# The order of the values' and the maxima's matmuls in four more steps of each attention batch

**Profile.** One profiled execution on the slowest core, in us unless ns is written; L12 is line 12 of the kernel. 1 busy time (PEld: TensorE's weight loads), 2 busy tenths in 40 slices (PEclk: granted clock), 3 DMA queues, 4 the chain that ended last, 5 costly groups with the idle time before them and its releaser, 6 DMA issues.

```text
span 1110.7 us, 19016 instructions
## 1 busy us (share of the span) xinstructions
PE 1023.2 (92%) x5518; PEld 665.4 (60%) x5520; DVE 419.5 (38%) x1039; ACT 349.2 (31%) x643; POOL 296.8 (27%) x387
## 2 busy tenths in 40 slices
PE   8889999999999878149999999999999999999995
PEld 6556666667665447126666666666666666666663
DVE  5667776777676334861111111111111111111110
ACT  2345555454554522041222222222222222222221
POOL 3011101101020000212334334343343343433432
PEclk9999999999999989559999999999999999999999
DMA  6153313132030015913675676676656767657433
GB/s 206 53 141 92 78 54 73 50 81 65 30 73 2 2 51 213 363 29 106 155 224 125 184 207 185 192 212 175 187 147 166 202 189 194 198 156 223 73 69 58
DMA packets 51513, 146.65 MB, mean 132 GB/s; under 512 B 9616, under 2 KB 18960, under 8 KB 47120
## 3 DMA queue, kind: packets, MB, share of 16 engines
q1 hardware_dynamic: 33840, 103.37, 27.9%
q0 software_dynamic: 17632, 42.74, 19.9%
HBM read 100.73 MB, written 29.36 MB: 117 GB/s over the span
## 4 chain that ended last, share of the span: by engine, by line
PE 53%; DMA 1%; issue 0%; ACT 0%; POOL 0%; DVE 0%; POOLq 0%; ACTq 0%
PE y_ps L1434 18%; PE g_ps L1417 15%; PE u_ps L1417 15%; PE xt_ps L1410 3%; PE at_ps L1426 2%; DMA out_x<-yb,yidx 1%; DMA xg<-xd,gidx 0%; ACT yb L1353 0%; POOL out_x L1321 0%; ACT xT L1342 0%; ACT sg L1346 0%; DVE a L1388 0%; DVE a L1389 0%; POOL gidx L1304 0%; POOLq L1319 0%
## 5 line engine op out<-in xcount | busy, mean ns | idle before, releaser
L1434 PE MATMUL y_ps<-W,aT 128*128 x468 | 213.9, 593 | 0.8 <-DVE aT L1375 0.8
L1321 POOL DMA_INDIRECT out_x<-yb,yidx x78 | 125.3, 1606 | 294.4 <-DMA out_x<-yb,yidx 127.8
L357 ACT ACTIVATE pt<-stp 128x512 f32<-128x512 f32 x256 | 139.2, 597 | 152.9 <-PE stp L646 152.3
L1417 PE MATMUL g_ps<-W,xT 128*128 x624 | 183.2, 437 | 0.9 <-ACT xT L1342 0.9
L1417 PE MATMUL u_ps<-W,xT 128*128 x624 | 181.3, 433 | 0.0
L476 DVE TENSOR_REDUCE mx<-s 128x2 f32<-128x512 f32 x256 | 163.0, 681 | 42.3 <-PE s L632 41.5
L1417 PEld LDWEIGHTS u_ps<-W,xT 128*128 128x128 f32 x624 | 119.1, 191 | 49.9 <-issue 0.8
L1388 DVE TENSOR_TENSOR a<-u_ps,sg 128x192 f32<-128x192 f32 x78 | 27.9, 357 | 291.3 <-ACT sg L1346 291.3
L1417 PEld LDWEIGHTS g_ps<-W,xT 128*128 128x128 f32 x624 | 113.5, 192 | 39.0 <-issue 2.5
L1346 ACT ACTIVATE sg<-g_ps 128x320 f32<-128x320 f32 x78 | 34.1, 437 | 305.6 <-PE u_ps L1417 305.6
L1434 PEld LDWEIGHTS y_ps<-W,aT 128*128 128x128 f32 x468 | 82.8, 190 | 75.7 <-issue 75.6
(11 more groups left out here) (172 smaller groups left out, 932.5 us busy)
## 6 DMA issues: line engine op xcount, KB each, us to landing
W<-in_wts SPq DMA_DIRECT2D x32, 2048.0 KB, 8.3
qst<-q SPq DMA_DIRECT2D x42, 256.0 KB, 4.8
xs<-in_x SPq DMA_DIRECT2D x8, 512.0 KB, 3.7
ctxT<-in_ctx SPq DMA_DIRECT2D x8, 512.0 KB, 3.4
xd<-r_xn SPq DMA_DIRECT2D x16, 256.0 KB, 2.0
out_x<-xs SPq DMA_DIRECT2D x1, 4096.0 KB, 13.9
kst<-k SPq DMA_DIRECT2D x48, 64.0 KB, 2.0
qst<-nm SPq DMA_DIRECT2D x128, 2.0 KB
```

The source lines that it names most:

```text
L357: act.activation(pt[g % 2][:, 2 * (j % 2) + r, :, :], stp[n % STP][:, :, :], ACT.Exp, scale=DH ** -0.5).then_inc(exp_done, 1)
L1321: pool.indirect_dma_start(out[:, :], bass.IndirectOffsetOnAxis(yidx[p][:, :], 0), yb[p][:, :], None, compute_op=ALU.add).then_inc(y_added, ...
L1417: m = pe.matmul(ps_[p][:, 0:IW], xT[p][:, c, :], W[:, bass.ds(buf, 1), (2 * c + g) * IW:(2 * c + g + 1) * IW] .rearrange("p a f -> p (a f) ...
L1434: m = pe.matmul(y_ps[:, :], aT[p][:, c, :], W[:, bass.ds(buf, 1), GW + c * D:GW + (c + 1) * D].rearrange("p a d -> p (a d)"), start=(c == ...
```

**Old kernel.**

| what | value |
| --- | --- |
| median of three runs | 1111.0 us |
| the profiled execution: time, span | 1112.42 us, 1110.7 us |
| TensorE matmul busy, whole span | 1023.2 us (92%) |
| VectorE, ScalarE busy | 419.5 us (38%), 349.2 us (31%) |
| 76 to 405 us (attention from the end of batch 0 on): TensorE, VectorE, ScalarE busy | 312.95, 217.15, 164.78 us of 329.00 |
| the same stretch: TensorE before `s`, waiting for `mx` | 6.5 us in 19 waits, the longest 1.1 us |
| the same stretch: TensorE before `ov`, waiting for `xo` | 2.6 us in 8 waits |

**Computes.**

```python
qh = (layernorm(x) @ Wq.T)   # 32 heads of 16
kh = (ctx @ Wk.T)            # 8 groups, each shared by 4 heads
vh = (ctx @ Wv.T)
score = einsum('bhqd,bhkd->bhqk', qh, kh) / 4
attn = softmax(score, axis=-1)
x = x + einsum('bhqk,bhkd->bhqd', attn, vh) @ Wfc.T + bfc
x = x + experts(layernorm(x))
```

**Patch.** The list of steps in which `values` is issued ahead of `scores_for_max` grows from four steps to all eight even ones. Steps 2, 4, 8 and 12 change; steps 0, 6, 10 and 14 were in the list already, and odd steps have no values.

```diff
-VALUES_FIRST = (0, 6, 10, 14)
+VALUES_FIRST = tuple(range(0, J, 2))
```

**Outcome.** The edit hardly moved the run time (-0.37%).

The changed kernel takes 1108.6 us (median of 22 runs, 1104.8 to 1112.99) where the kernel before takes 1112.92 us (22 runs, 1109.65 to 1116.59). The ratio is 0.9963, 95% interval 0.9951 to 0.9974: 4.1 us faster, between 2.9 and 5.5.

A forecast was written before the change was run, and what follows sets the result against it. In attention TensorE's own instruction order sets the time (busy 312.95 of 329.00 us); only waits ending at swapped pairs can be saved. Gains of 1.1, 1.1, 0.8 and 1.0 us sum to 4.0 us: 1107.0 us expected, between 1104.5 and 1110.0.

The forecast's parts named there:

- Where nothing waits, the swap is neutral: Batches 1 to 5: no waits end at a swapped pair, so the pair takes as long in the other order.
- The pairs in batches 6 and 7 give 1.1, 0.8 and 1.1 us: Values put first fill TensorE's waits: batch 6 step 4, 1.1 us; batch 7 step 2, 0.8; step 4, 1.1.
- These gains carry on to the end, since the next values wait for ScalarE counted from the next scores: After the swapped pairs, the next `ov` waits for ScalarE counted from the next scores, so the gain carries on.
- Batch 0, step 12, gives 1.0 us: Batch 0, step 12: values put first save about 1.0 us of TensorE's waiting.
- Batch 0, step 2, gives nothing, because the transfer before step 8 would absorb it: Batch 0, step 2: a similar wait counted as nothing, since a maxima transfer stops TensorE in step 8.
- The way to a slower end: Odd steps: VectorE late by 0.2 us at some 25 places, adding 5 us; 1112 us, or 1115 us.

**Why the prediction was right, and which terms were off.**

The forecast was 4.0 us less (1107.0 us from 1111.0 us), measured were 4.1 us (2.9 to 5.5): 1108.6 us against 1112.92 us. Attention runs through 8 batches of 16 steps; the change puts the values' product ahead of the maxima's scores (those from which VectorE takes each query's maximum) in steps 2, 4, 8 and 12. The main cause of the gain is that the values' matmuls fill the time in which TensorE waited for VectorE's maxima. With the order changed at only four places, where that wait ended at a swapped pair, the kernel was 4.0 us faster (ratio 0.9964, 0.9944 to 0.9984). With it changed only in batches 1 to 5, 20 places without such a wait, nothing changed (ratio 1.0006, 0.999 to 1.0023). With half of each maximum's work left out, the old order gained 8.5 us and the two orders came out the same within the spread, 0.9924 (0.9895 to 0.9953) and 0.9918 (0.9887 to 0.9949). That forecast and result agree to 0.1 us is partly luck: of the forecast's terms less stayed than was added up, and the measured time holds something that these terms do not.

*Where nothing waits, the swap is neutral.* Right: from batch 1 to batch 5 the same stretch took 179.78 us before and 179.76 us after, with 16 swapped pairs in it.

*The pairs in batches 6 and 7 give 1.1, 0.8 and 1.1 us.* Right to within 0.03 us: 1.08, 0.81 and 1.07 us, from start to start of the neighbouring scores.

*These gains carry on to the end, since the next values wait for ScalarE counted from the next scores.* This step failed. In the sum only the wait for ScalarE was followed beyond the pair; the next maxima stood in the forecast only as a way to a slower end. In the odd step that follows, the maxima's scores came too early for VectorE and took back 0.56 us in step 5 of batches 6 and 7, and 0.69 us between steps 3 and 4 of batch 7, where a transfer of the maxima ended late as well. Batch 6 lost another 0.24 and 0.28 us in steps 3 and 7. The wait of the values for ScalarE (`xo`) that vanished in step 6 returned 0.52 us each time. Of 3.0 us, 1.9 us stayed: 0.76 us over all of batch 6, its step 12 included, and 1.16 us in batch 7.

*Batch 0, step 12, gives 1.0 us.* Between the two traces it gave 0.48 us. The forecast took VectorE's time up to there as fixed, but it differs by execution. Three operations on 128x2 numbers, 0.15 to 0.16 us each elsewhere, ran beside GpSimd's work. VectorE before, then after (start, us, line):

```profile
74.61 0.84 DVE L426 SCALAR_TENSOR_TENSOR fix<-mv,root 128x2 f32<-128x2 f32 x1
75.48 1.08 DVE L429 SCALAR_TENSOR_TENSOR fix<-fix,root 128x2 f32<-128x2 f32 x1
76.59 0.16 DVE L432 SCALAR_TENSOR_TENSOR rstd<-fix,root 128x2 f32<-128x2 f32 x1
```

```profile
72.07 0.44 DVE L426 SCALAR_TENSOR_TENSOR fix<-mv,root 128x2 f32<-128x2 f32 x1
72.55 1.20 DVE L429 SCALAR_TENSOR_TENSOR fix<-fix,root 128x2 f32<-128x2 f32 x1
73.78 1.08 DVE L432 SCALAR_TENSOR_TENSOR rstd<-fix,root 128x2 f32<-128x2 f32 x1
```

Together 2.08 us before and 2.72 us after: VectorE lost 0.64 us more, which is about what is missing. The swap is not needed for that: in the kernel with only batches 1 to 5 changed and in the one with only the four places changed, whose order up to these operations is that of the kernel before, they took 3.10 and 2.88 us, and with steps 2, 4 and 8 of batch 0 changed 1.57 us. The stretch from the key projection in step 12 to the next scores took 2.2 us more than the three operations in four executions with the old order there, and 1.1 us more in two with the new order. For the same time of VectorE the swap so gave 1.1 us, about the size that was forecast, where VectorE was this late; how late it is differs by execution.

*Batch 0, step 2, gives nothing, because the transfer before step 8 would absorb it.* Open. Step 2 itself became 0.27 us shorter, and the wait for that transfer went from 1.34 us in the trace of before to 0.85 us in that of after. But executions with the same order up to there waited 1.34 us, 0.55 us and not at all, and others with step 2 swapped waited 0.82 and 1.84 us, so two traces cannot tell whether it is absorbed. With steps 2, 4 and 8 of batch 0 changed alone the ratio was 0.9994 (0.9972 to 1.0017): too small to be told from nothing.

From start to start the two traces so show 3.1 us in place of 4.0 us: 1.9 us in batches 6 and 7, 0.48 us in step 12 of batch 0, 0.27 us in its step 2, and 0.46 us in its steps 8 to 10, of which 0.50 us is the wait for the transfer that differs by execution. That lies at the lower end of the measured 2.9 to 5.5 us. What may lie in between is TensorE's clock: its mean over the span was 0.9617 in 49 executions of the kernel before and 0.9627 in 22 of the kernel after. In those 49 executions 0.001 of mean clock went with 0.7 us of time, so that this is worth about 0.7 us, an estimate. But the standard error of that difference is 0.0006, and the kernel with batches 1 to 5 changed alone had 0.9626 without any gain. So this rest is open. By the same estimate the kernel with only the four places changed (mean clock 0.9623) owes 0.4 of its 4.0 us to the clock, and the kernel with all places but these four (0.9633, 2.7 us faster, 0.3 to 5.1) 1.1 us. The trace of before has three stretches at half clock, 4.3 us together, that the trace of after does not show; they are no measure of the change, as such stretches lie elsewhere in each execution.

The way to a slower end, 0.2 us of lateness at some 25 odd steps, did not come about in batches 1 to 5, where the odd steps have projections in them; it did in batches 6 and 7, where they have few, with 0.24 to 0.69 us at a place in place of 0.2 us.

**What to carry to other kernels.**

When an engine that runs in program order sets the time, look in the timeline for waits that end at one of two neighbouring, independent pieces of work, and put the other first; the gain is the wait, as far as the work that fills it lasts (1.08 us for a product of 1.0 us), and places without a wait give nothing. Then follow the late engine one step further, since it has become no faster: here 0.56 us of a place's 1.08 us came back as a wait in the next step, and 1.9 of 3.0 us stayed. Where the differences are below half a per cent, count starts in the trace and time parts of the change; one profiled span says little, as the same code's spans differ by more. A wait read from one trace can itself be chance: with the old order the stretch around one of the swapped pairs took between 3.78 and 5.30 us in four executions.

**What the runs showed of the hardware.**

Three small operations of VectorE, each with two inputs in SBUF, did not end before the operation that GpSimd was running. GpSimd's list in the kernel after, beside VectorE's three operations above (`fix` and `rstd`):

```profile
71.23 2.50 POOL L259 TENSOR_TENSOR xs<-xs,Bfc 128x512 f32<-128x512 f32 x2 [26.27 <-DMA Wfc<-in_wfc]
73.68 1.16 POOL L270 TENSOR_TENSOR q<-qres,q 128x512 bf16<-128x512 f32 x1
```

The first row is two operations, so they end near 72.48 (half of 2.50 us) and 73.73 us, and the third ends at 74.84 us; VectorE's three end at 72.51, 73.75 and 74.86 us, one behind each. The Trainium skill (SBUF — State Buffer, section "SBUF: two separate sides", part "Who interferes with whom") says that the two engines share a pair of ports as an exclusive lock, and that a VectorE instruction with two inputs in SBUF contends with a GpSimd instruction that reads SBUF. The trace agrees: the third operation took 1.08 us in place of 0.16 us. VectorE's reductions of the maxima, which have one input, took no longer beside GpSimd's work: in the trace of before two of them took 1.28 us both at 73.41 us, beside it, and at 77.25 us, after it.

TensorE's clock fell to half after short waits, and not always after the same ones. In the trace of before it did so at 341 us, after waits of 1.08 and 0.21 us in step 11 of batch 6; in the trace of after the same two waits, 1.08 and 0.21 us at 336.6 us, are followed by full clock. The three stretches of the trace of before cost 1.59, 1.22 and 1.50 us. The Trainium skill (TensorE: Matmul & The Clock Gate, section "What's actually happening") says that the window in which the engine's activity is watched runs freely and does not start anew with a kernel; that where the stretches lie differs by execution agrees with this.

Executions also differ before any changed instruction: the maxima's scores that wait 2.03 us in the entry of batch 0 start at 31.77, 33.48, 34.43 and 35.58 us in four kernels whose programs are the same up to there. Times of the kernel before ranged from 1106.57 to 1120.7 us in 49 runs.
